# Perceiver layers on eight cores: squares of complex numbers with three products, weights loaded in parts, and the last attention taken batch by batch

## The chip, the cores and the metric

The kernel runs as one program on the eight NeuronCores of one Trainium2 chip. Each core takes two of the sixteen batches, 128 rows of 256 channels, and the cores exchange nothing. The metric is the device time of the slowest core in microseconds (us). The profile shows one execution of the program, on its slowest core; engines are called PE (TensorE), DVE (VectorE), ACT (ScalarE), POOL (GpSimd) and SP (SyncE, which here issues nearly all transfers).

## The reference

Six residual layers work on `x` (16 batches, 64 tokens, 256 channels), three of them with weights called L0 and three L1. `ctx` has 1601 rows of 192 channels for each batch.

```python
x = x + L0_xattn(layernorm(x), ctx)   # 4 heads, top-32 attention on ctx gives c_t; then:
    #   h = layernorm(x)*(1+gate*scale_in) + gate*shift_in     (scale, shift from c_t: "film")
    #   K = 2*Re(sum_n dC[d,n]*exp(dtA[d,n]*l)),  64 states n, 64 lags l
    #   y = irfft(rfft(h)*rfft(K)) + h*D_skip; film again; + GELU feed-forward of 1024; layernorm
x = x + L0_attn(layernorm(x))         # 16 heads, rotary, pages
x = x + L0_ffn(layernorm(x))          # 8 experts, top 2, and a shared one
x = x + L1_xattn(layernorm(x), ctx)   # 16 heads on all 1601 rows
x = x + L1_attn(layernorm(x)):        # 16 heads of 64, 16 memory keys
    dots = mix_heads(q @ k.T, pre_proj);  causal
    dots = those not below the 64th largest of each row;  p = softmax(dots)
    out  = (mix_heads(p, post_proj) @ v) @ Wo + bo
x = x + L1_ffn(layernorm(x))          # relu feed-forward, two layernorms
```

## The kernel before

The program is written by hand, engine by engine, with semaphores. Its stages are lettered: A (top-32 attention of the first layer, and the preparation of the convolution's kernel), B (film, convolution by a discrete Fourier transform written as products, feed-forward), C, D, E, F and G (the five other layers). The order of the work on each engine is the order in which the functions `pe_A`, `act_A`, `dve_A`, `pool_A`, `pe_B` and so on write it; nothing schedules it afterwards. A `wait_ge` on an engine holds up all that is queued behind it on that engine.

What the change touches:

- **Stage A on POOL (`pool_A`).** The 64 lags are built from powers of a complex number of each state and channel: `cmul` makes four products, a difference and a sum. Five of its calls multiply a number by itself. Between the powers stand `prob(r)` for the four units r (two batches with two pairs of heads), which turn exponentials into probabilities; ACT's copy of the scores of unit 2 waits for `prob(0)`, and PE's `mean(r)` for `prob(r)`. At the end POOL scales the two rows of film biases (line 1026) and masks the lag products (`lagprod`, line 1032).
- **Stage A on PE.** After the lag products come `mean(2)`, `film_rows(0)`, `mean(3)`, `film_rows(1)`, `gather(1)` and, in between the small products behind it, the transform of the convolution's kernel, `kernel_dft(n, first, last)` for the halves n of the channels. It accumulates in bank 5, which also holds part of the means, and so waits for these to be copied out (`meanT`).
- **DVE in stage A** looks for the 32 largest scores of the units one after the other (lines 883 and 886) and at the end makes the probabilities of the last unit (`chosen_last`, line 863).
- **Weights.** Region `W1` holds `wB` (film, Fourier tables), then `wB2` (the feed-forward of stage B), later `wD` (the experts) and `wF`. The Fourier table `kdft` and the turned coefficients `coefT` lie where `wB2` goes, so SP loads `wB2` after `kfreq`, the end of the kernel's transform; ahead of it in SP's queue are the twelve pieces of the key stack of batch 0 (`stack(0)`), behind it those of batch 1, and then `wD`, which waits for the end of stage B.
- **Stage E's end on PE.** Four biases for stage F (`causal_bias`) stand between the last sums and the four output products (`out_product`).
- **Stage F.** After the head mixing, ACT takes the exponentials of eight blocks of a batch and then of the other; DVE finds the 64th largest of the two late blocks (of 80 keys, sixteen must go) with both batches in turns; PE mixes both batches' probabilities (`turned_mix`), ACT copies four pieces out, PE multiplies by the values, DVE copies the two outputs, and PE projects them.

PE fills waits with the products of stage E's values (`pe_fill`), a fixed number at each place. A layer's normalisation runs over DVE, POOL (a power, line 381) and DVE.

## Time and profile before

| what | value |
|---|---|
| time, median of two runs | 293.28 us (292.11 and 294.45) |
| time of the profiled execution | 292.21 us |
| its span on the slowest core, core 6 | 290.4 us, mean granted TensorE clock 0.963 |
| core 2, core 7 | 289.6 and 289.2 us, clock 0.963 |
| core 4, core 3 | 284.9 and 282.5 us, clock 0.980 and 0.988 |
| busy on core 6: PE, DVE, ACT, POOL | 89%, 59%, 43%, 29% |
| chain that ended last, by engine | PE 50%, DVE 15%, POOL 11%, ACT 8%, DMA 6% |
| in that chain, the load of `wB2` | 5% |

The profiled execution's time is 1.8 us above the span, which runs from the first to the last instruction of core 6. The clock is the share of full speed that the throttle granted: it has two levels, 0.50 (1.2 GHz) and 1.00 (2.4 GHz), and a mean in between tells how long each of them held. A share of busy time is a mean over seven stages with different limits, so what follows is read stage by stage. A product of 32-bit numbers leaves two records of PE in the trace (x2), since it is made in two passes.

### The profile page before, as it was taken

Reading aid. Unit: us, or ns where it says so; the run is one execution under the profiler, and the core shown is the slowest. Engines: PE = TensorE matmul, PEld = TensorE weight load, DVE = VectorE, ACT = ScalarE, POOL = GpSimd, SP = SyncE. Lnnn points to the kernel's source line nnn. Section 1 sums busy time; section 2 is a strip of 40 time slices with the busy share of each in tenths; the row PEclk is TensorE's granted clock in tenths of the full one; section 3 lists DMA queues with packets and bytes.
Section 4 is the critical chain, followed back from the end, with each engine's and each line's share of the span. In section 5 each row is a group of like instructions: output and inputs, shape, how many; then the busy total and the mean of one; then the engine's idle time right before and its main releaser. Section 6 shows DMA issues by size and latency. Waiting matters only on the chain.

```text
span 290.4 us, 6654 instructions; the slowest of 8 cores (282.5 to 290.4 us)
## 1 busy us (share of the span) xinstructions
PE 257.7 (89%) x2827; PEld 187.1 (64%) x2827; DVE 171.1 (59%) x349; ACT 123.7 (43%) x241; POOL 84.4 (29%) x142
## 2 busy tenths in 40 slices
PE   8899998899899947999899889898999998977982
PEld 8544544466777727877789654675667868746781
DVE  3899999999961230245356347589886130485103
ACT  4256557587431331435321230385656802286030
POOL 2869999999670010110000400000000000042001
PEclk9999999999999995999999995899999999999799
DMA  7999600003908996978020397200000008000000
GB/s 144 263 261 254 246 0 2 1 0 90 276 7 177 193 295 127 197 259 311 16 100 2 108 325 242 42 2 6 2 5 6 5 0 291 2 0 2 0 0 18
DMA packets 11849, 31.07 MB, mean 107 GB/s; under 512 B 3717, under 2 KB 7817, under 8 KB 10795
## 3 DMA queue, kind: packets, MB, share of 16 engines
q1 hardware_dynamic: 11524, 30.37, 38.2%
q8 instruction: 22, 0.36, 0.6%
q10 hardware_dynamic: 296, 0.28, 0.4%
q14 instruction: 7, 0.06, 0.1%
HBM read 25.38 MB, written 0.13 MB: 88 GB/s over the span
## 4 chain that ended last, share of the span: by engine, by line
PE 50%; DVE 15%; POOL 11%; ACT 8%; issue 7%; DMA 6%; SPq 3%; POOLq 0%; ACTq 0%; DVEq 0%
PE PS L1456 5%; PE PS L2010 5%; DMA w_region<-in_wB 5%; PE PS L1508 4%; PE PS L2011 4%; SPq L1927 3%; DVE keys_region L1664 3%; PE PS L1484 3%; ACT keys_region L349 3%; PE PS L580 2%; PE PS L471 2%; ACT z_region L349 2%; PE PS L473 2%; PE PS L1788 2%; PE PS L595 2%
## 5 line engine op out<-in xcount | busy, mean ns | idle before, releaser
L381 POOL TENSOR_TENSOR bn<-bn,mhalf 128x1 f32<-128x1 f32 x10 | 6.0, 603 | 143.6 <-DVE bn L363 143.6
L349 ACT ACTIVATE z_region<-PS 128x256 f32<-128x256 f32 (+11 forms) x40 | 23.1, 615 | 41.8 <-PE PS L390 21.2
L1614 ACT ACTIVATE keys_region<-PS 124x1024 f32<-124x1024 f32 (+1 forms) x28 | 26.4, 962 | 15.9 <-PE PS L1484 15.6
L1664 DVE TENSOR_REDUCE keys_region<-PS 128x1 f32<-128x401 f32 x48 | 25.6, 572 | 6.6 <-PE PS L1456 6.4
L349 ACT ACTIVATE keys_region<-PS 128x400 bf16<-128x400 f32 (+8 forms) x48 | 21.3, 482 | 18.5 <-PE PS L422 10.2
L886 DVE MATCH_REPLACE8 z_region<-z_region 128x1601 f32<-128x1601 f32 x16 | 29.0, 1810 | 0.0
L883 DVE MAX8 z_region<-z_region 128x8 f32<-128x1601 f32 x15 | 27.4, 1827 | 0.4
L349 ACT ACTIVATE values_region<-PS 124x256 f32<-124x256 f32 (+2 forms) x28 | 11.9, 427 | 34.7 <-PE PS L473 32.6
L1456 PE MATMUL PS<-z_region,keys_region 97*64 97x401 bf16 x128 | 22.5, 381 | 2.7 <-DVE keys_region L1670 1.2
L2010 PE MATMUL PS<-z_region,w_region 128*128 128x128 f32 x84 | 18.1, 300 | 5.3 <-DMA w_region<-in_wB 4.8
L1484 PE MATMUL PS<-keys_region,z_region 100*64 100x128 bf16 (+2 forms) x416 | 19.2, 221 | 1.3 <-ACT keys_region L349 1.2
L1484 PEld LDWEIGHTS PS<-keys_region,z_region 100*64 100x64 bf16 (+2 forms) x416 | 15.3, 109 | 4.7 <-ACT keys_region L349 1.9
L2010 PEld LDWEIGHTS PS<-z_region,w_region 128*128 128x128 f32 x84 | 14.2, 212 | 6.1 <-DMA w_region<-in_wB 5.2
L2011 PE MATMUL PS<-z_region,w_region 128*128 128x128 f32 x84 | 17.5, 293 | 0.0
L471 PE MATMUL PS<-wv,z_region 128*124 128x256 f32 (+1 forms) x52 | 16.9, 408 | 0.0
L1508 PE MATMUL PS<-keys_region,values_region 124*17 124x64 f32 (+1 forms) x832 | 16.7, 221 | 0.0
L473 PE MATMUL PS<-wv,z_region 65*124 65x256 f32 (+1 forms) x52 | 16.6, 401 | 0.0
L421 PE MATMUL PS<-z_region,wk 128*128 128x400 f32 (+1 forms) x32 | 14.0, 520 | 0.9 <-ACT keys_region L349 0.8
L1508 PEld LDWEIGHTS PS<-keys_region,values_region 124*17 124x17 f32 (+1 forms) x832 | 12.2, 97 | 3.6 <-issue 2.4
L560 PE MATMUL PS<-z_region 65*128 65x512 f32 (+1 forms) x32 | 13.9, 516 | 0.2 <-DMA z_region<-z_region 0.2
L1456 PEld LDWEIGHTS PS<-z_region,keys_region 97*64 97x64 bf16 x128 | 7.0, 114 | 10.9 <-DVE keys_region L1664 3.8
L2011 PEld LDWEIGHTS PS<-z_region,w_region 128*128 128x128 f32 x84 | 14.0, 210 | 0.0
(335 smaller groups left out, 520.0 us busy)
## 6 DMA issues: line engine op xcount, KB each, us to landing
z_region<-keys_region SPq DMA_DIRECT2D x24, 200.1 KB, 5.5
w_region<-in_wD SPq DMA_DIRECT2D x1, 4008.0 KB, 16.8
w_region<-in_wF SPq DMA_DIRECT2D x1, 3072.0 KB, 14.2
w_region<-in_wB SPq DMA_DIRECT2D x1, 2048.0 KB, 13.4
values_region<-in_wG SPq DMA_DIRECT2D x1, 2048.0 KB, 10.4
z_region<-in_ctx SPq DMA_DIRECT2D x2, 1008.0 KB
w_region<-in_wB SPq DMA_DIRECT2D x1, 1792.0 KB
z_region<-in_wC SPq DMA_DIRECT2D x1, 1412.0 KB, 9.9
```

Source lines behind the costliest of these rows:

```text
L349: return nc.scalar.activation(o, i, ACT.Copy, scale=scale)
L471: mm(o, ctxT[b][:, 0, js], wv1[:, 0, :], start=True, stop=False)
L473: mm(o, ctxT[b][0:CD1 + 1, 1, js], wv1[0:CD1 + 1, 1, :], start=False, stop=True).then_inc(S["values_psum"], 1)
L883: own.step(v.max(t8, src))
L886: last = v.match_replace(rest[q], t8, src, LOW)
L1456: i_ = mm(PS[h * T:(h + 1) * T, piece_bank(s, n), 0:js.stop - js.start], eqz[b][0:97, 2 * p + h, :], ekst[b][0:97, p, js], start=True, sto ...
L1484: i_ = mm(PS[k:k + m, 2 * (g % 2) + i, p * P:(p + 1) * P], ekst[b][0:KR, q, at + k:at + k + m], flat(eqz[b][0:KR, 2 * q:2 * q + 2, :]), st ...
L1508: i_ = mm(PS[to:to + HW + 1, 6 + s % 2, at:at + T], eV[b][0:r, c, 2 * PAIRS * half + h, :], eP[g % RING][0:r, i, h * T:(h + 1) * T], start ...
L1614: nc.scalar.activation(eP[g % RING][0:r, 0:n, :], PS[0:r, 2 * (g % 2):2 * (g % 2) + n, :], ACT.Exp).then_inc(S["E_p"], 1)
L1664: v.tensor_reduce(emx[s % 2][:, n // len(PIECES), n % len(PIECES):n % len(PIECES) + 1], PS[:, piece_bank(s, n), 0:js[1] - js[0]], AXX, ALU ...
L2010: mm(out_, lhs[0], rhs[0], start=True, stop=False)
L2011: return mm(out_, lhs[1], rhs[1], start=False, stop=True)
```

## The change

1. `square` takes the place of `cmul` at the five places where a number is multiplied by itself: three products, a difference and a sum.
2. The two film rows are scaled on ACT, ahead of the first copy of the lag products, and no longer on POOL. The second of these copies comes before ACT's exponentials of the last 32 scores. POOL masks the first half of the lag products without waiting for the last unit's scale (`rowdiag`), and the second half after it.
3. The kernel's transform accumulates in bank 0. Half of it for n=0 stands between `mean(2)` and `mean(3)`, and `film_rows(0)` ahead of both. In stage B the Fourier products run with batch 1 first, since bank 0 is also that of batch 0.
4. `kdft` moves to the end of `W1` and `xf` to the values' region. `wB2` is loaded in two parts: the first (3328 of 4096 columns) after the lag products, ahead of `stack(0)`; the rest, three of the eight chunks of the second product, where all of it stood. `wD` is loaded in two parts as well, its small tables and the gate weights once the inverse transform has read `wB`.
5. At the end of stage E the output products come first and the biases behind them; the last bias goes behind the turning of stage F's input, and six idle products ahead of that are gone.
6. Stage F works by batch: ACT takes the early exponentials of both batches before the late ones, DVE finishes batch 0 before batch 1, PE multiplies batch 0 by its values before the late mix of batch 1, and the values and outputs of batch 0 are copied by ACT, those of batch 1 by DVE.

```diff
+        coefT = Arena(W1, wB2_at).take(D // DB, LB, DB)
+        kdft = Arena(W1, width(W_D) - LB * P).take(LB, P)
+        HIDDEN_READY = 5
+        B2_CUT = width(W_B2[:1]) + HIDDEN_READY * D
+        D_CUT = width(W_D[:4])
...
+            film_rows(pe, mm, 0)
             mean(2)
-            film_rows(pe, mm, 0)
+            kernel_dft(pe, mm, 0, 0, 4)
             mean(3)
             film_rows(pe, mm, 1)
             gather(1)
-            kernel_dft(pe, mm, 0, 0, 2)
+            kernel_dft(pe, mm, 0, 4, 6)
             gathered_turn(1)
-            kernel_dft(pe, mm, 0, 2, 4)
+            kernel_dft(pe, mm, 0, 6, LB)
             context_values()
-            kernel_dft(pe, mm, 0, 4, 6)
+            kernel_dft(pe, mm, 1, 0, 4)
...
+            def square(o, x):
+                tmp = [ctmp[:, i, 0] for i in range(3)]
+                g.tensor_tensor(tmp[0], x[0], x[0], ALU.mult)
+                g.tensor_tensor(tmp[1], x[1], x[1], ALU.mult)
+                own.step(g.tensor_tensor(tmp[2], x[0], x[1], ALU.mult))
+                g.tensor_tensor(o[0], tmp[0], tmp[1], ALU.subtract)
+                own.step(g.tensor_tensor(o[1], tmp[2], tmp[2], ALU.add))
...
-            pool.wait_ge(S["rowdiag"], UNITS)
             for n in range(2):
+                if n:
+                    pool.wait_ge(S["rowdiag"], UNITS)
                 pool.wait_ge(S["lag_raw"], n + 1)
...
+                if c == HIDDEN_READY:
+                    pe.wait_ge(S["kdft_in"], 16 * 2)
                 i_ = mm(o, hid[:, c, :], wB2["w2"][:, c, :], start=False, stop=c == 7)
...
         def pe_F(pe, mm, mm2):
-            idle_products(mm, 3, 6)
             pe.wait_ge(S["xn"], XN.index("F") + 1)
             pe_turn(pe, 0, xn).then_inc(S["x_tp"], 1)
+            causal_bias(mm, 7)
...
+            pe.wait_ge(S["F_early"], 1)
+            pe.wait_ge(S["F_late"], B)
+            turned_mix(0, range(LATE))
+            pe.wait_ge(S["F_p"], 1)
+            turned_mix(0, range(LATE, 8))
+            pe.wait_ge(S["F_early"], 2)
+            turned_mix(1, range(LATE))
+            heads(0)
+            pe.wait_ge(S["F_p"], 2)
+            turned_mix(1, range(LATE, 8))
+            heads(1)
...
+            for r in range(3):
+                for i in range(2):
+                    smallest(0, r, i)
+            for i in range(2):
+                smallest(1, 0, i)
+            keep(0, 0)
+            keep(0, 1)
+            smallest(1, 1, 0)
+            inverse(0)
+            smallest(1, 1, 1)
+            normalised(0)
...
+            sp.wait_ge(S["lag_psum"], 2)
+            load(wB2_all[:, 0:B2_CUT], ins["wB2"][:, 0:B2_CUT], "wB2_in")
             sp.wait_ge(S["cx_psum"], 2)
             stack(0)
             sp.wait_ge(S["kfreq"], 1)
-            load(wB2_all, ins["wB2"], "wB2_in")
+            load(wB2_all[:, B2_CUT:], ins["wB2"][:, B2_CUT:], "kdft_in")
...
             stack(1)
+            sp.wait_ge(S["wC_in"], 16)
+            sp.wait_ge(S["B_y_psum"], 1)
+            load(wD_all[:, 0:D_CUT], ins["wD"][:, 0:D_CUT], "wC_in")
             sp.wait_ge(S["B_out"], 1)
-            load(wD_all, ins["wD"], "wD_in")
+            load(wD_all[:, D_CUT:], ins["wD"][:, D_CUT:], "wD_in")
```

SP's queue at the end of stage A; `keys_region` pieces are those of `stack(0)`, and each row names the semaphores that it waits for. Before:

```order
L1927 DMA z_region<-in_wC 128x2824 [waits maskbias,powers]
L1927 DMA z_region<-keys_region 32x2x1601 [waits cx_psum]
L1927 DMA z_region<-keys_region 32x2x1601 x11
L1927 DMA w1_region<-in_wB2 128x4096 [waits kfreq]
L1927 DMA z_region<-rows 1x8x1601 [waits made,cx_out]
```

And in the changed kernel:

```order
L1984 DMA z_region<-in_wC 128x2824 [waits maskbias,powers]
L1984 DMA w1_region<-in_wB2 128x3328 [waits lag_psum]
L1984 DMA z_region<-keys_region 32x2x1601 [waits cx_psum]
L1984 DMA z_region<-keys_region 32x2x1601 x11
L1984 DMA w1_region<-in_wB2 128x768 [waits kfreq]
L1984 DMA z_region<-rows 1x8x1601 [waits made,cx_out]
```

The larger part of `wB2` has moved ahead of the twelve pieces and waits for the lag products instead of the kernel's transform; 768 columns stay at the old place.

PE from the end of stage A to the Fourier products of stage B, line 495 before (499 now) being the kernel's transform, 497 (501) its row of `D_skip`, 1057 (1073) the film products and 1066 (1083) the Fourier products of the rows. Before:

```order
L495 MATMUL PS<-values_region,w1_region 128x128 x2
L1057 MATMUL PS<-w1_region,z_region 128x512 [waits B_ct]
L1057 MATMUL PS<-w1_region,z_region 128x512
L495 MATMUL PS<-values_region,w1_region 128x128 x2
L497 MATMUL PS<-rows,w1_region 128x128
L495 MATMUL PS<-values_region,w1_region 128x128 [waits meanT,kdft_in,lagprod]
L495 MATMUL PS<-values_region,w1_region 128x128 x7
L497 MATMUL PS<-rows,w1_region 128x128
L1066 MATMUL PS<-w1_region 128x256 [waits xf]
```

And in the changed kernel:

```order
L499 MATMUL PS<-values_region,w1_region 128x128 [waits lag_raw,kdft_in,lagprod]
L499 MATMUL PS<-values_region,w1_region 128x128 x3
L1073 MATMUL PS<-w1_region,z_region 128x512 [waits B_ct]
L1073 MATMUL PS<-w1_region,z_region 128x512
L499 MATMUL PS<-values_region,w1_region 128x128 x4
L501 MATMUL PS<-rows,w1_region 128x128
L1083 MATMUL PS<-values_region,w1_region 128x256 [waits xf]
```

Six products of the transform that stood behind the film product now stand ahead of it, and four are left behind it instead of ten; the wait for the means (`meanT`) has become one for the copy of the lag products (`lag_raw`).

PE at the end of stage E, from the last sums on; line 1584 before (1603 now) is `causal_bias`, 1523 (1543) `sum_rows`, 1530 (1550) `out_product` with two products each, 386 the idle products and 390 (394) the turning of stage F's input. Before:

```order
L1584 MATMUL PS<-w1_region,first 128x320 [waits E_max,wF2_in]
L1523 MATMUL PS<-keys_region,wE 128x128 [waits E_acc]
L1584 MATMUL PS<-w1_region,first 128x320
L1530 MATMUL PS<-w1_region,keys_region 64x256 [waits E_o,wo1_in]
```

And its end:

```order
L1584 MATMUL PS<-w1_region,first 128x320
L1530 MATMUL PS<-w1_region,keys_region 64x256 [waits E_o]
L1530 MATMUL PS<-w1_region,keys_region 64x256
L1584 MATMUL PS<-w1_region,first 128x320
L386 MATMUL PS<-ones 128x128 x6
L390 MATMUL PS<-first,xn 128x128 [waits xn]
```

And in the changed kernel, from the last output product on:

```order
L1550 MATMUL PS<-w1_region,keys_region 64x256 [waits E_o]
L1550 MATMUL PS<-w1_region,keys_region 64x256
L1603 MATMUL PS<-w1_region,first 128x320 [waits E_max,wF2_in]
L1603 MATMUL PS<-w1_region,first 128x320 x2
L394 MATMUL PS<-first,xn 128x128 [waits xn]
L394 MATMUL PS<-first,xn 128x128
L1603 MATMUL PS<-w1_region,first 128x320
```

The last output product now waits for `E_o` alone, with no bias ahead of it; three biases follow it, and the fourth stands behind the turning, where nothing stood.

## Rows read from the trace of the kernel before

**Rows 1.** Chain that ended last, stages A and B: start us, us, what

```profile
40.18 2.99 POOL z_region L980
43.19 1.57 ACT z_region L349 x2
...
97.18 13.41 DMA w_region<-in_wB
```

**Rows 2.** PE's timeline, stage B: start, us, engine, line, op, [idle before, releaser]

```profile
105.26 0.60 PE L473 MATMUL PS<-wv,z_region 65*124 65x256 f32 x2
110.64 0.79 PE L2010 MATMUL PS<-z_region,w_region 128*128 128x128 f32 x2 [4.78 <-DMA w_region<-in_wB]
...
116.64 0.69 PE L1090 MATMUL PS<-rows,ones 1*128 1x256 f32 x2
```

**Rows 3.** Stretches: us, busy (x) PE, PEld, DVE, ACT, POOL; PEclk, DMA share, GB/s

```profile
75.20:101.00 25.80, 25.80 (x238) 19.99 (x239) 11.85 (x18) 6.30 (x15) 7.89 (x6) 1.00 0.67 154
110.70:115.00 4.30, 4.30 (x20) 4.30 (x21) 0.00 (x0) 0.55 (x3) 0.00 (x0) 0.50 0.61 128
241.00:248.30 7.30, 7.25 (x64) 7.22 (x64) 0.69 (x1) 1.19 (x2) 0.00 (x0) 1.00 0.66 242
269.00:272.00 3.00, 3.00 (x7) 2.46 (x8) 0.00 (x0) 0.00 (x0) 0.00 (x0) 0.50 0.00 0
```

**Rows 4.** POOL's and ACT's timelines in stage A

```profile
31.23 0.46 POOL L957 TENSOR_TENSOR values_region<-z_region 128x128 f32<-128x128 f32 x1
...
81.28 4.76 POOL L1032 TENSOR_TENSOR values_region<-values_region,first 128x1024 f32<-128x1024 f32 x2 [3.92 <-DVE z_region L857]
...
77.23 1.02 ACT L349 ACTIVATE values_region<-PS 128x1024 f32<-128x1024 f32 x1 [2.14 <-PE PS L622]
```

**Rows 5.** DVE's timeline at the end of stage A

```profile
79.58 1.19 DVE L863 SCALAR_TENSOR_TENSOR z_region<-z_region 128x992 f32<-128x992 f32 x1
...
82.56 1.56 DVE L368 SCALAR_TENSOR_TENSOR w_region<-xn,bn,gains 128x256 f32<-128x256 f32 x1
```

**Rows 6.** PE's timeline of core 7, start of the feed-forward of stage B

```profile
108.62 0.80 PE L2010 MATMUL PS<-z_region,w_region 128*128 128x128 f32 x2 [3.30 <-DMA w_region<-in_wB]
```

**Rows 7.** SP's queue: start, us of issuing, what, x pieces

```profile
104.37 15.67 SPq L1927 DMA_DIRECT2D z_region<-keys_region  x12
123.73 0.35 SPq L1927 DMA_DIRECT2D w_region<-in_wD  x1
```

**Rows 8.** Transfers by issue: KB, median us from issue to landing

```profile
w_region<-in_wD SPq DMA_DIRECT2D x1, 4008.0 KB, 16.8
```

**Rows 9.** DVE's and PE's timelines, stages C and D

```profile
135.19 1.23 DVE L1255 TENSOR_TENSOR keys_region<-PS,keys_region 128x1024 f32<-128x1024 f32 x1
...
147.29 0.36 PE L2010 MATMUL PS<-w_region,z_region 128*128 128x8 f32 x2 [0.56 <-ACT z_region L349]
```

**Rows 10.** PE's and DVE's timelines at the end of stage E

```profile
235.71 0.81 PE L1584 MATMUL PS<-w_region,first 128*128 128x320 f32 x2
236.45 1.08 PE L1530 MATMUL PS<-w_region,keys_region 113*64 113x256 f32 x4
...
234.34 0.29 DVE L1689 TENSOR_TENSOR keys_region<-keys_region 113x128 f32<-113x128 f32 x1
```

**Rows 11.** Stage F: PE's groups by line, then ACT's and PE's timelines

```profile
L1764 PE MATMUL PS<-z_region 128*80 128x128 f32 x32 | 4.0, 277 | 2.6 <-POOL z_region L2078 2.6
...
264.11 2.83 ACT L349 ACTIVATE z_region<-PS 80x512 f32<-80x512 f32 x3 [0.77 <-PE PS L1764]
...
266.07 2.09 PE L1783 MATMUL PS<-z_region 80*64 80x64 f32 x64
268.94 5.40 PE L1788 MATMUL PS<-z_region 128*128 128x256 f32 x16 [0.79 <-DVE z_region L1876]
```

**Rows 12.** Stretch 166 to 190 us on two cores, columns as in rows 3

```profile
166.00:190.00 24.00, 20.74 (x340) 13.34 (x338) 19.18 (x38) 10.96 (x19) 0.00 (x0) 1.00 0.55 152
...
166.00:190.00 24.00, 20.79 (x152) 12.72 (x152) 14.73 (x30) 6.22 (x13) 0.85 (x1) 0.79 0.67 200
```

171 lines of the change are left out of this document (87 added, 84 removed).

## The prediction

> **What bounds the kernel now.** I read the chain that ended last first, because busy shares mix seven stages. Its longest single piece is a load: the feed-forward weights of stage B, issued at 97.18 and landing 13.41 us later [rows 1]. PE's timeline shows what that does: PE has nothing to do from about 105.8 on, and its first feed-forward product starts at 110.64 after 4.78 us of waiting for that load [rows 2]. The stretches then tell the second half of the price: from 110.7 to 115.0 the granted clock is 0.50, so the products after the wait run at 1.2 GHz [rows 3]. Ahead of that, from 75.2 to 101.0, PE is busy for 25.80 of 25.80 us [rows 3]; there only an earlier start or less work on PE can help, not another order. What sets that start is POOL: its `prob(0)` ends at 43.17, ACT's copy of the scores follows at once, and PE's chain hangs on it [rows 1].
>
> **The change part by part.** The sum is made against the profiled execution, 292.21 us with a span of 290.4.
>
> *Squares.* A product of 128x128 on POOL lasts 0.46 us, spaced by about 0.41 [rows 4]. Two of the five squares stand ahead of `prob(0)`, so it comes 0.8 us earlier, and with it ACT's copy, the key products, `mean(0)` and all that PE does behind it. The other three squares make POOL another 1.2 us earlier, where PE is already the later one: nothing. DVE's search for the largest scores does not move: it is one unbroken row up to 79.58 [rows 5], and its last scale, which POOL awaited too, allows `mean(3)` only from about 81.2 [rows 4]. This is where the moved pieces count. PE would come to `mean(3)` at about 80.9 and stand until 81.2; with four transform products (about 1.0 us, eight records) in front it arrives at 81.8 and does not wait, and these products are missing later, in a stretch that is full. So the 0.8 us survive. Bounds: 0, if something holds PE up in the stretch, and 1.1, if the few small gaps around the gather close too. I take **0.8**.
>
> *Film rows on ACT.* ACT was idle for 2.14 us ahead of its first copy of the lag products [rows 4]. Two instructions over 512 elements of one partition have no row there; the same copy of 1024 elements takes 1.02 us [rows 4], so the two are between 0.4 and 2.0 us, and fit the gap: nothing. Without that gap they would delay `film_rows(0)` and `lagprod` by their length.
>
> *Lag products earlier.* POOL masks a half in 2.38 us (two in 4.76) and began at 81.28, after DVE's last scale [rows 4]. Now the first half runs from about 77.3 to 79.7. On DVE an instruction over 256 elements that ran inside POOL's 81.28 to 86.04 took 1.56 us, while one over 992 elements outside took 1.19 [rows 4, 5]. So if the first half slips past 79.6, `chosen_last` is held and `mean(3)` with it; by the times above they touch by 0.1 us, and PE is not there before 81.8. I count nothing and keep 1.0 us as the bound. The Trainium skill (SBUF — State Buffer, "Who interferes with whom") puts it more sharply: a DVE instruction with two operands in SBUF blocks against a GpSimd instruction that reads SBUF, and the one that was issued first holds the shared ports for the whole of it. By that rule alone the early mask is a risk of up to its 2.38 us; 0.6 us of slack on PE stand against it.
>
> *`wB2` in parts.* The first part no longer waits for `kfreq` nor for twelve pieces of stack, only for the lag products, at about 78. 3328 of 4096 columns at the old rate (13.41 us for all) are 10.9 us, so it lands near 89 or, if the load ahead of it still runs, a little over 90: some 15 us before it is needed. The second part is issued where all of it was, near 97. Even if it took the 13.41 us of the whole, it would land at 110.6; the sixth chunk of the second product is wanted at about 111. So the wait of 4.78 us goes. The first product is 32 records; in stage F 64 records take 7.25 us at clock 1.00 [rows 3], so 32 take 3.6, against the 6.00 between 110.64 and 116.64 [rows 2]. If the gap is gone, the clock has no reason to fall, and 2.4 us go as well. Together **7.15**. What is late next: the layernorm's turn, from which PE now goes on at once. Lower bound 5.6: core 7 waited 3.30 [rows 6], and with the same 2.4 this is what a core with a shorter wait gains.
>
> *What comes earlier by 8 us.* The stack of batch 1 is issued in 15.67 us from 104.37 on [rows 7], while the 2 MB of `wB2` were in flight. Now it starts near 103.5 and ends by 119 even at that pace; DVE wants it at 135.19 [rows 9] less 8, at 127. `wD` was issued at 123.73, took 16.8 us and was wanted at 147.29 [rows 7 to 9], 6.8 us after landing. Issue and need both move by 8 us, and its first part is issued before; nothing. The wait for `B_y_psum` that SP has in front is long over when SP gets there, and behind it stands only the second part.
>
> *End of stage E.* The last output product started at 236.45, behind a bias of 0.7 us, though DVE had its operand at 234.63 [rows 10]. In the new order it waits for that operand alone. `sum_rows`, from which the operand comes, now stands behind an output product (1.08) instead of a bias (0.81) [rows 10], so the operand is 0.3 us later: the product starts at 235.0, a gain of 1.45. The three biases, 0.8 us each at most, stand beside the normalisation that follows, in place of one bias and the idle products. The fourth stands behind the turn, where PE waits 0.56 us for ACT anyway [as in rows 9], and may cost 0.1. I take **1.4**, between 1.0 and 1.8.
>
> *Stage F by batch.* POOL and ACT have batch 0's early blocks 0.6 us sooner. DVE gives batch 0 some 1.5 us sooner, at about 262.5, but batch 1, which is last, still near 264.1, where ACT's copies began [rows 11]: DVE's work is the same. From there to the projection it was 4.8 us: three copies on ACT, 0.94 each, then the heads, 1.05 a batch, then DVE's copy [rows 11]. Now PE, once batch 0 is there, has its late mix (4 of 32 records of 4.0 us), batch 1's early mix (12, 1.5) and heads(0) (1.05) before it can turn to batch 1's late mix: 262.5 + 0.5 + 1.5 + 1.05 = 265.6. Then 0.5 for the mix, 0.94 for one copy, 1.05 for the heads, 0.7 for DVE's copy and some 0.2 of semaphores: 269.0, against 268.94. Two copies fewer in the chain, and a batch of heads more. I take **0**, within 0.7 either way. The projection then runs 5.40 us, part of it at clock 0.50 [rows 3, 11]; I leave that as it is.
>
> Sum: 0.8 + 7.15 + 1.4 + 0 = 9.35 us, span 281.0, time 282.9. The profiled execution is 1.1 us below the median of the two runs and agrees with the lower one; from the median it would be 283.9. I forecast **283.0**.
>
> **Rivals.**
> *The low clock of stage E is gone on the slow cores.* Core 6 has a mean clock of 0.79 between 166 and 190 us, core 4 has 1.00 [rows 12]: 10 us at the half level, 5 us lost. The change does nothing there, but everything arrives 8 us earlier. Three cores had it, so on all three it is unlikely to vanish: 0.12, and 278.
> *The clock of stage B's feed-forward stays low* though the wait is gone: 282.9 + 2.4 = 285.3. Against it: the clock was 1.00 up to 101.0 under the same work [rows 3]. 0.08.
> *The weights are still waited for*, because the first part is held up or the second is late: 282.9 + 7.15 = 290. Against it are the 15 us of margin. 0.06.
> *The clock falls in stage F's first products,* since six idle products are gone: 64 records at 0.215 us (20 in 4.30 at clock 0.50) instead of 7.25 are 6.5 us more [rows 3], 289.4. For it: the layernorm's hole. Against it: three biases fill most of that hole. 0.05. The Trainium skill (TensorE: Matmul & The Clock Gate, "HAM oscillation — how this bites in real kernels") has the rule behind it: gaps in which PE waits let the clock fall, and what follows starts slow; it would keep the idle products.
> *Slower than before:* the low clock of stage E holds on for longer. Each us at 0.50 costs half a us where PE is the bound; the gain of 9.35 is eaten when it holds 19 us longer than its 10 us, and 295 is reached at 24 us. It never gave way so late on any core here: 0.03.
>
> **How the numbers follow.** The forecast has 0.66, and with its terms at their low ends (0, 5.6, 1.0, -0.7) and the median's 1.1 it reaches 287.4, at their high ends about 281. The first rival takes the range down to 278; the clock rival lies inside. I give 278 to 287.4, which leaves out the last three rivals, 0.14. About 2% (5.9 us) is what a measurement of this kernel can tell from no change: faster than 287.4 are the forecast and the first two rivals, 0.86; the two near 290 are no change, 0.11; slower 0.03.
>
> **What would show it.** The row of PE's first feed-forward product without a wait for a load, and clock 1.00 in that stretch; B's end 8 us earlier; `mean(3)` directly behind the transform products; the last output product of stage E waiting for DVE; F's projection as long after F's first product as before. I am wrong if PE waits for `wB2` or `wD` all the same, or if a low clock turns up in a stage that had none.

## The result and the profile after

The change makes the kernel faster by 2.9%: the ratio of the times is 0.971, with a 95% interval from 0.966 to 0.976. Against the 292.1 us of the kernel before (median of ten executions) this is 283.6; forecast were 283.0, in a range from 278.0 to 287.4. The plain median of the changed kernel is 286.85 us (twelve executions, 282.65 to 305.18; two more on record took 283.88 and 318.87), 5.3 us less than before, since in eight of the twelve a pair of neighbouring cores had a mean granted clock of 0.85 to 0.95, in the profiled one cores 2 and 3, which ran at 0.81 from 235 us on; the ratio leaves these eight out, and the rows below are those of core 7, the slowest of the other six cores.

The cores of the profiled execution (span, mean granted clock):

```profile
core 2: 285.1 us, clock 0.945
...
core 5: 275.1 us, clock 0.997
...
core 7: 281.3 us, clock 0.975
```

Core 7 needs 9.1 us less than core 6 did before (290.4). The two can be compared, as both had the low clock (0.50) at the start of stage E and in stage F's projection, and neither ran at 0.81. Stage B on PE comes first, as in [rows 2] (start, us, engine, line, operation; in brackets the idle time before and what ended it):

```profile
103.84 0.60 PE L477 MATMUL PS<-wv,z_region 65*124 65x256 f32 x2
104.28 0.38 PE L2072 MATMUL PS<-z_region,w_region 128*128 128x128 f32 x2
...
107.94 0.69 PE L1107 MATMUL PS<-rows,ones 1*128 1x256 f32 x2
```

No bracket stands at 104.28: PE goes from the last value product straight into the feed-forward, and its 32 records take 3.66 us instead of 6.00. The stretches of core 7 (us, PE busy and instructions, granted clock, DMA share, GB/s) show why, beside [rows 3]:

```profile
104.30:107.90 3.60, 3.60 (x33) 1.00 0.73 141
164.80:175.20 10.40, 10.38 (x41) 0.52 0.67 190
...
232.00:260.00 28.00, 23.99 (x257) 1.00 0.10 42
259.80:265.00 5.20, 5.20 (x16) 0.67 0.01 3
```

The clock of the feed-forward is 1.00 where it was 0.50. It is still at the lower level at the start of stage E and in stage F's projection; between 232 and 260 us, where six idle products are gone, it is 1.00. The loads of `wB2` and the pieces of the key stack in SP's queue, which answer to [rows 7]:

```profile
77.69 0.35 SPq L1984 DMA_DIRECT2D w_region<-in_wB  x1
86.61 9.48 SPq L1984 DMA_DIRECT2D z_region<-keys_region  x12
96.14 0.58 SPq L1984 DMA_DIRECT2D w_region<-in_wB  x1
96.82 5.61 SPq L1984 DMA_DIRECT2D z_region<-rows  x4
102.95 11.17 SPq L1984 DMA_DIRECT2D z_region<-keys_region  x12
```

The profile's list of DMA issues gives 9.9 us to landing for the first (1664 KB) and 8.9 for the second (384 KB). So they land at 87.6 and 105.0, 16.7 us ahead of the first product and some 6 ahead of the sixth chunk of the second.

Stage A on all engines, beside [rows 4, 5]:

```profile
73.66 0.70 ACT L353 ACTIVATE rows<-rows,gate 1x512 f32<-1x512 f32 x1
74.27 0.80 ACT L804 ACTIVATE rows<-rows,ones,gate 1x512 f32<-1x512 f32 x1
77.01 2.07 POOL L1048 TENSOR_TENSOR values_region<-values_region,first 128x1024 f32<-128x1024 f32 x1 [4.58 <-ACT values_region L353]
...
79.19 1.19 DVE L873 SCALAR_TENSOR_TENSOR z_region<-z_region 128x992 f32<-128x992 f32 x1
...
80.30 1.16 PE L499 MATMUL PS<-values_region,w_region 128*128 128x128 f32 x8
...
81.38 0.83 PE L584 MATMUL PS<-z_region 128*64 128x64 f32 x21
```

The film rows take ACT 1.4 us and end before the first lag product can be copied. POOL's first mask ends at 79.08, 0.11 us before DVE starts on the last scores, which take the 1.19 us that they took before. PE goes from the transform products to `mean(3)` at 81.38 without a wait.

The end of stage E on PE, as in [rows 10]:

```profile
225.01 0.49 PE L1543 MATMUL PS<-keys_region,wE 113*128 113x128 f32 x2
225.42 1.09 PE L1550 MATMUL PS<-w_region,keys_region 113*64 113x256 f32 x8
226.87 1.08 PE L1550 MATMUL PS<-w_region,keys_region 113*64 113x256 f32 x4 [0.35 <-DVE keys_region L1708]
227.88 1.88 PE L1603 MATMUL PS<-w_region,first 128*128 128x320 f32 x6
230.47 0.44 PE L394 MATMUL PS<-first,xn 128*128 128x128 f32 x2 [0.71 <-DVE xn L370]
```

The last output product waits for DVE and nothing else. And stage F, as in [rows 11], the normalised late probabilities (L1910) and POOL's early ones (L2140) among them:

```profile
251.76 0.99 POOL L2140 TENSOR_TENSOR z_region<-z_region 128x480 f32<-128x480 f32 x1
252.00 0.94 DVE L1910 TENSOR_TENSOR z_region<-z_region 128x160 f32<-128x160 f32 x1
...
252.99 1.97 PE L1783 MATMUL PS<-z_region 128*80 128x128 f32 x16 [1.00 <-DVE z_region L1910]
...
253.90 0.32 DVE L1910 TENSOR_TENSOR z_region<-z_region 128x160 f32<-128x160 f32 x1
...
254.89 1.15 PE L1794 MATMUL PS<-z_region 80*64 80x64 f32 x32
...
255.97 0.66 PE L1783 MATMUL PS<-z_region 128*80 128x128 f32 x4
...
257.75 1.15 PE L1794 MATMUL PS<-z_region 80*64 80x64 f32 x32 [1.11 <-ACT z_region L353]
```

PE does the heads of batch 0 (254.89) ahead of the late mix of batch 1 (255.97), although DVE had finished that batch at 254.22, and then the heads of batch 1 wait for ACT's copy of that mix.

**Where the 9.1 us came from.** The stretches between the same events on PE, core 6 before and core 7 after; where no load is waited for and the clock is 1.00, they agree to some hundredths between the cores of a kernel (but for the third row, which is 0.3 to 0.4 us longer on cores 4 and 6 of the changed kernel; see e4):

| from, to | before | after | difference |
|---|---|---|---|
| start of the span, POOL's first product for the powers | 18.92 | 18.54 | -0.38 |
| that product, `prob(0)` | 21.22 | 20.29 | -0.93 |
| `prob(0)`, PE's lag products | 35.00 | 34.99 | -0.01 |
| lag products, end of B's first feed-forward product | 41.50 | 34.12 | -7.38 |
| from there to the turn of E's input | 49.38 | 49.39 | 0.01 |
| E's turn, last product of its attention | 66.33 | 66.74 | 0.41 |
| from there to the turn of F's input | 7.70 | 6.40 | -1.30 |
| F's turn, first product | 1.00 | 1.00 | 0 |
| F's first product, its projection | 27.89 | 28.31 | 0.42 |
| from there to the end of the span | 21.46 | 21.52 | 0.06 |

The first row is the start of the core, which varies between cores in both kernels, and the sixth is the low clock of stage E, which the sum of the prediction left as it was. The fifth holds stages C and D: `wD` in parts and the stack of batch 1 cost and gain nothing.

### The profile page after: what moved, and what is told of

Same layout as the page of the kernel before. It is cut to its first block, busy times and chain, and to the rows that moved or that the text cites. A ratio compares the mean times of both kernels' runs of the same rounds, so it can differ in the third digit from the quotient of the medians.

```text
span 285.1 us, 6634 instructions; the slowest of 8 cores (275.1 to 285.1 us)
## 1 busy us (share of the span) xinstructions
PE 259.5 (91%) x2815; PEld 188.1 (66%) x2815; DVE 171.1 (60%) x351; ACT 124.8 (44%) x243; POOL 79.6 (28%) x135
## 4 chain that ended last, share of the span: by engine, by line
PE 56%; DVE 18%; POOL 9%; issue 7%; ACT 6%; DMA 1%; POOLq 0%; DVEq 0%; ACTq 0%
PE PS L1476 5%; PE PS L1528 4%; PE PS L2072 4%; PE PS L2073 4%; DVE keys_region L1683 3%; PE PS L1504 3%; ACT keys_region L353 3%; PE PS L584 2%; PE PS L475 2%; PE PS L1814 2%; PE PS L477 2%; PE PS L599 2%; ACT z_region L353 2%; PE PS L499 2%; POOL bn L385 1%
## 5 line engine op out<-in xcount | busy, mean ns | idle before, releaser
L353 ACT ACTIVATE z_region<-PS 128x256 f32<-128x256 f32 (+11 forms) x40 | 22.8, 604 | 44.3 <-PE PS L394 21.5
L353 ACT ACTIVATE keys_region<-PS 128x400 bf16<-128x400 f32 (+8 forms) x48 | 21.3, 482 | 17.4 <-PE PS L426 9.4
L1476 PE MATMUL PS<-z_region,keys_region 97*64 97x401 bf16 x128 | 21.8, 368 | 3.1 <-DVE keys_region L1689 1.5
L2072 PE MATMUL PS<-z_region,w_region 128*128 128x128 f32 x84 | 16.8, 283 | 0.0
L1528 PE MATMUL PS<-keys_region,values_region 124*17 124x64 f32 (+1 forms) x832 | 16.7, 220 | 0.0
L2073 PE MATMUL PS<-z_region,w_region 128*128 128x128 f32 x84 | 16.6, 280 | 0.0
L561 PE MATMUL PS<-z_region 128*128 128x512 f32 (+1 forms) x32 | 13.8, 512 | 0.0
L2072 PEld LDWEIGHTS PS<-z_region,w_region 128*128 128x128 f32 x84 | 13.1, 196 | 0.7 <-issue 0.5
```

Of the source, the lines that this page charges most:

```text
L353: return nc.scalar.activation(o, i, ACT.Copy, scale=scale)
L1476: i_ = mm(PS[h * T:(h + 1) * T, piece_bank(s, n), 0:js.stop - js.start], eqz[b][0:97, 2 * p + h, :], ekst[b][0:97, p, js], start=True, sto ...
L1528: i_ = mm(PS[to:to + HW + 1, 6 + s % 2, at:at + T], eV[b][0:r, c, 2 * PAIRS * half + h, :], eP[g % RING][0:r, i, h * T:(h + 1) * T], start ...
L2072: mm(out_, lhs[0], rhs[0], start=True, stop=False)
L2073: return mm(out_, lhs[1], rhs[1], start=False, stop=True)
```

## The experiments

Twelve kernels were run. In each, the stretches of the table above were read on all eight cores of the profiled execution. A ratio is to the kernel before, measured beside the run, with its 95% interval; where it says none, the record has no ratio. The median is that of all executions.

| run | ratio | median us | lag products to end of first feed-forward product | cores with a low clock at E's start | E's attention to F's turn | F to projection |
|---|---|---|---|---|---|---|
| before | 1 | 292.1 | 39.20 to 41.50 | 3 | 7.70 | 27.90 |
| after | 0.971 [0.966, 0.976] | 286.85 | 34.12 | 6 | 6.40 | 28.32 |
| e1 | 0.990 [0.987, 0.992] | 291.17 | 40.69 to 42.49 | 4 | 6.40 | 28.32 |
| e2 | 0.987 [0.970, 1.003] | 291.14 | 38.49 to 39.64 | 5 | 6.40 | 28.31 |
| e3 | 0.962 [0.956, 0.967] | 285.62 | 34.12 | 4 | 6.40 | 27.90 |
| e4 | 0.973 [0.962, 0.984] | 285.75 | 34.12 | 8 | 6.40 | 28.31 |
| e5 | 0.988 [0.984, 0.993] | 287.84 | 34.22 | 6 | 7.70 | 27.90 |
| e6 | none | 288.68 | 34.12 | 7 | 7.70 | 28.32 |
| e7 | 0.971 [0.959, 0.983] | 285.40 | 34.12 | 7 | 6.40 | 27.16 |
| e8 | 0.972 [0.962, 0.982] | 284.67 | 34.12 | 0 | 6.40 | 28.32 |
| e9 | 0.962 [0.954, 0.970] | 281.14 | 34.12 | 0 | 6.40 | 27.17 |
| e10 | 0.965 [0.959, 0.970] | 281.56 | 34.12 | 0 | 6.40 | 27.16 |
| e11 | none | 295.10 | 39.41 to 41.89 | 0 | 7.70 | 27.90 |
| e12 | 0.963 [0.954, 0.972] | 281.59 | 34.12 | 0 | 6.40 | 27.17 |

Where no range stands the cores agree within 0.05 us (but for one core of e5 with 28.03 in the last column). F's column is that of cores at clock 1.00; on cores at 0.81 it was 28.6 to 31.1. A core counts in the fifth column if it needs over 64 us from E's turn to its last attention product: those take 65.2 to 68.4, the others 62.4 to 63.6.

**e1: `wB2` whole, at its old place.**

```diff
-            sp.wait_ge(S["lag_psum"], 2)
-            load(wB2_all[:, 0:B2_CUT], ins["wB2"][:, 0:B2_CUT], "wB2_in")
...
-            load(wB2_all[:, B2_CUT:], ins["wB2"][:, B2_CUT:], "kdft_in")
+            load(wB2_all, ins["wB2"], "wB2_in")
```

> The changed kernel with wB2 loaded whole behind stack(0) again, all else as changed. My theory: the early first part is worth the wait and the clock behind it, 7.2 us. PE's first feed-forward product waits again for a load, 4 to 5.5 us, and its 32 records take 6.0 us instead of 3.66 because the clock is 0.50 behind the wait; the time is 7.2 us above the changed kernel's 283.6, so about 290.8 (ratio to the kernel before 0.99 to 1.00). Rival: most of the gain comes from everything ahead of the load being earlier (the transform of the convolution's kernel, the film rows); then the wait is under 2 us, the clock stays at 1.00, and the time is below 287.

PE's timeline on core 0:

```profile
108.47 0.80 PE L2068 MATMUL PS<-z_region,w_region 128*128 128x128 f32 x2 [4.48 <-DMA w_region<-in_wB]
...
115.00 0.69 PE L1107 MATMUL PS<-rows,ones 1*128 1x256 f32 x2
```

and a stretch of it:

```profile
108.50:114.00 5.50, 5.50 (x26) 0.50 0.52 101
```

The wait is back (4.48 us here, 5.40 on core 5), and the clock is 0.50 behind it; the 32 records take 5.16 to 6.53 us on the eight cores. The end of the feed-forward comes 6.6 to 8.4 us later after the lag products than in the changed kernel, 7.3 in the mean, and the time is 291.17. The rival is out.

**e2: the same, with PE kept at work during the wait.**

```diff
+            idle_products(mm, 2, 18)
             pe.wait_ge(S["wB2_in"], 16)
```

> As the run before, with 18 products of ones on PE (0.27 us each, 4.8 us) ahead of its wait for wB2. It separates the two halves of the term. My theory: the wait itself stays (the first feed-forward product starts as late as without them, within 0.4 us), but PE never pauses, so the clock stays at 1.00 and the 32 records take 3.7 us instead of 6.0: 2.4 us faster than the run before, about 288.4. Rival: the clock falls for another reason, for instance the traffic of the load or the time of the stage; then the records take 6.0 us and the time is that of the run before, 290.8.

Core 0 again, its timeline and a stretch:

```profile
104.42 4.18 PE L390 MATMUL PS<-ones 128*128 128x128 f32 x36
109.32 0.49 PE L2069 MATMUL PS<-z_region,w_region 128*128 128x128 f32 x2 [0.71 <-DMA w_region<-in_wB]
...
113.08 0.69 PE L1108 MATMUL PS<-rows,ones 1*128 1x256 f32 x2
```

```profile
109.30:113.10 3.80, 3.78 (x33) 1.00 0.40 73
```

The load lands as late as ever, but the clock is 1.00 and the records take 3.76 us on every core. The stretch from the lag products is 39.27 us in the mean of the cores, against 41.45 in e1 and 34.12 in the changed kernel. So the 7.3 us of the term are 5.15 of waiting and 2.2 of clock, and the clock falls because PE stands still, not because the load is under way. The time itself does not show the 2.2 us: five cores had the low clock of stage E in its profile against four in e1, and a pair was at 0.81.

**e3: stage F as before**, with both batches in turns; the functions are those of the kernel before.

> The changed kernel with stage F's mixing, exponentials, search and heads for both batches in turns, as before; the end of stage E and the last bias as changed. On cores with full clock the changed kernel needs 28.31 us from stage F's first product to its projection and the kernel before 27.89. Theory from the traces: stage F by batch costs 0.4 us, and this run has 27.9 again; the time is 283.2. Theory of the prediction: the two orders are equal (0, within 0.7). Rival: the difference of 0.4 comes from the end of stage E (last bias behind the turn), and this run has 28.3 as well.

All eight cores took 27.89 to 27.91 us from F's first product to the projection, those of the changed kernel at full clock 28.31 or 28.32. Stage F by batch costs 0.42 us, and the end of stage E has no part in it. The ratio, 0.962, is lower by more than these 0.4 us would make it; in this profile four cores had the low clock of stage E, not six, and the two intervals touch.

**e4: four products at the squares.**

```diff
-            square(wp[1], wp[0])
+            cmul(wp[1], wp[0], wp[0])
...
-            square(part(big, 4), part(big, 2))
+            cmul(part(big, 4), part(big, 2), part(big, 2))
```

> The changed kernel with four products at the five squares. Theory: the 0.8 to 1.0 us that PE is earlier from the lag products on comes from the two squares ahead of the first unit's probabilities; here PE's lag products start at 75.1 instead of 74.2, the feed-forward of stage B 0.8 to 1.0 us later, and the time is 284.5 (0.9 us more). Rival: it comes from the order on PE, and the lag products start later but the small gaps close, so that the feed-forward starts at the same time as in the changed kernel, within 0.2 us.

From POOL's first product to `prob(0)` it takes 21.2 to 21.3 us again instead of 20.3, and five cores start the lag products between 73.96 and 75.12. The other three start them at 76.2 to 76.7. On core 6, PE's first row behind its wait for ACT, whose copies wait for `prob(0)`, and a stretch:

```profile
45.17 0.34 PE L434 MATMUL PS<-keys_region,minus 128*128 128x400 bf16 x1 [1.99 <-ACT keys_region L353]
```

```profile
44.00:52.00 8.00, 6.78 (x61) 0.79 0.01 2
```

PE stands still for 1.99 us there, and the clock behind is at the lower level for a while, which makes 1.55 us more on these cores. This happened on 5 of the 32 cores of the four kernels with four products (before, e4, e5, e11), with pauses of 1.37 to 1.99 us; other cores of these kernels paused up to 1.83 us and kept the clock. On the 80 cores of the ten kernels with three products it never happened; the longest such pause on a core of the changed kernel is 0.52 us, in all ten 1.05 us. So the squares bring `prob(0)` 0.93 us forward on every core and take away, beside that, a fall of the clock that some cores suffer. PE does not get the whole of it everywhere: on 59 of these 80 cores the lag products follow `prob(0)` by the same 35.0 us as before, and on 21 they come 0.1 to 0.9 us later than that (cores 4 and 6 of the changed kernel: 35.30 and 35.36), since there ACT is still at its copies of keys when `prob(0)` ends. The time (285.75, with a ratio of 0.973 beside 0.971) does not resolve 0.9 us.

**e5: the load in parts alone, in the kernel before.** Its difference to the kernel before is the placing of `kdft`, `coefT` and `xf`, the two loads and the wait at the sixth chunk, as in the diff of the change.

> The kernel before with one part of the change alone: the Fourier table at the end of W1, and wB2 loaded in two parts, the first behind the lag products. Theory: this part needs none of the others. PE's first feed-forward product waits for no load, its 32 records take 3.66 us at clock 1.00, and the feed-forward ends 34.2 us after PE's first lag product on every core, where the kernel before takes 39.3 to 41.5: 7.2 us, a ratio of 0.975. Rival: without the earlier lag products and film rows the second part comes too late, so that PE waits in the middle of the second product, and less than 5 us are gained, ratio above 0.982.

PE's timeline on core 0, whose lag products start at 74.09:

```profile
104.64 0.39 PE L2016 MATMUL PS<-z_region,w_region 128*128 128x128 f32 x2
...
108.30 0.69 PE L1092 MATMUL PS<-rows,ones 1*128 1x256 f32 x2
```

There is no wait for the load, and the feed-forward ends 34.22 us after the lag products on every core: the part needs none of the others, and all the rest of the change adds 0.10 there. Yet the ratio is 0.988 and not 0.975. Six cores had the low clock in stage E where the profile of the kernel before had three, and the slowest core (286.1 us) began its lag products at 77.68, with the low clock of e4 and a late start. The stretch gained what was said; stage E took some of it back.

**e6: the end of stage E as before** (the four biases between the output products, none behind the turn, six idle products ahead of it).

> The changed kernel with the end of stage E as before: four biases between the output products, none behind the turn, six idle products ahead of it. Theory: the term of 1.4 is 1.3; from the last product of stage E's attention to the end of the last output product it takes 5.18 us instead of 3.88, on each core, stage F's first product follows the turn by 1.00 us as before, and the time is 284.9. Rival: the bias behind the turn costs what the end gains, and the turn of stage F's input is then at most 0.6 us later than in the changed kernel.

From the last attention product to F's turn 7.69 to 7.70 us instead of 6.40, on every core: 1.30. F's first product follows the turn by 1.00 in both, and F takes 28.32 with the idle products as without. The time (288.68; 284.9 was expected) adds nothing to this: cores 0 and 1 ran at 0.81 from 238 us on in the profiled execution.

**e7: two lines of stage F exchanged.**

```diff
-            heads(0)
             pe.wait_ge(S["F_p"], 2)
             turned_mix(1, range(LATE, 8))
+            heads(0)
```

> The changed kernel with two lines of PE's stage F exchanged: the late mix of batch 1 (0.66 us) ahead of the heads of batch 0 (1.15 us). Theory: stage F by batch lost 0.4 us because the heads of batch 0 stand in front of that mix, while DVE had its operand 1.7 us before; ACT's last copy, for which the heads of batch 1 wait 1.11 us, then starts 1.0 us earlier. From stage F's first product to the projection 27.25 us instead of 28.31, that is 0.65 less than the kernel before. Rival: the heads of batch 0 now stand behind the mix and ACT's copies are the bound; then 28.0 to 28.3, no gain.

PE's timeline on core 0:

```profile
249.17 2.41 PE L1783 MATMUL PS<-z_region 128*80 128x128 f32 x20 [1.00 <-DVE z_region L1910]
251.51 2.42 PE L1794 MATMUL PS<-z_region 80*64 80x64 f32 x64
```

The 20 products of the mixes run in one row, and the heads of both batches (64) follow without a wait for ACT. 27.16 us on the six cores at full clock, 1.16 less than the changed kernel and 0.74 less than the kernel before. The gain by batch is there; the order on PE had used it up. The ratio is that of the changed kernel (0.971), since the slowest cores are others: seven had the low clock of stage E in this profile, and cores 2 and 3 ran at 0.81.

**e8: five products in the gaps at the start of stage E.**

```diff
             for n in range(NM):
...
+                idle_products(mm, 3, {4: 3, 6: 1, 8: 1}.get(n, 0))
                 scores_piece(0, n)
```

> The changed kernel with five products of ones on PE between the first score products of stage E, where PE waits for DVE (three in the gap of 0.82 us, one in each of the next two of 0.37 us). On six of eight cores of the changed kernel's profile the clock falls to 0.50 there, for 7 to 11 us, and turn to last attention product takes 65.2 to 67.2 us instead of 62.5. Theory: the gaps let the clock fall; filled, every core takes 62.5 to 63.1, and the slowest core, and with it the time, is some 4 us shorter: 279.5. Rival: the gaps do not decide (two cores with the same gaps kept the clock), and several cores still take 65 to 67; the time stays at 283.6 or is 0.3 longer.

Three stretches of core 6 and, below, two of core 4:

```profile
164.00:175.00 11.00, 9.75 (x92) 1.00 0.69 165
175.00:178.40 3.40, 3.40 (x62) 0.50 0.00 0
232.00:255.00 23.00, 21.36 (x190) 0.82 0.00 1
```

```profile
164.00:175.00 11.00, 10.09 (x86) 1.00 0.89 259
232.00:255.00 23.00, 19.45 (x199) 1.00 0.07 30
```

At the start of stage E the clock stays at 1.00 on all eight cores, as the theory said, and they take 62.6 to 63.6 us (62.5 and 63.0 on the two cores of the changed kernel that kept the clock). Core 6 had a fall of 3.4 us later in the stage, behind 175.0, and is the one with 63.6. The time does not follow (0.972). In the profiled execution cores 2, 3, 6 and 7 ran at the clock of 0.81 from some 232 us on and ended at 280.9 to 282.9, the other four at 275.0 to 277.7.

**e9, e10, e12: e7 and e8 together,** e10 with seven products in stage F as well, e12 with the three products of the first gap alone.

> The changed kernel with the exchange in stage F and the five products in the gaps at stage E's start together. Each alone did on every core what its theory said (27.16 us from stage F's first product to the projection; 63 us from stage E's turn to its last attention product), yet neither time moved, since other cores set it: those with a low clock in stage E in the one, two pairs of neighbouring cores at a granted clock of 0.81 from about 230 us on in the other. Theory: the two add up on every core that keeps its clock, 273.5 to 276 us of span there, and the time, set by pairs at 0.81 in some executions, is 280 (ratio 0.958). Rival: the fed stage E makes the 0.81 of neighbouring cores more frequent, what is gained in E is given back behind 230 us, and the time is 283 again.

> As the run before, with seven more products of ones in stage F, four ahead of the first turned mix (PE waits 1.17 us there) and three ahead of the late mix of batch 0 (1.00 us). Theory: the projection of stage F, which ran at a low clock on three of six cores of the changed kernel (5.4 us instead of 3.7), is at full clock on every core that is not one of a pair at 0.81; where the run before has that already, nothing changes, and the time is the same within 0.5 us. Rival: the products hold up the mixes, or more products bring more cores to 0.81; then it is 1 us or more slower than the run before.

> The changed kernel with the exchange in stage F, and products of ones only in the first gap of stage E's start (three in 0.82 us), the two gaps of 0.37 us left as they are. Theory: the longest gap decides; every core takes 63 us again, as with all three filled, and the time is 280 (ratio 0.96). Rival: the sum of the gaps decides, so that some cores, between one and four of eight, fall to 0.50 again and take 65 us or more, and the time is 282.5.

e9's profiled execution had no pair at 0.81: 277.55 us, all eight cores between 273.7 and 275.7. Of its seven executions two were like that (277.55, 278.25), the other five, each with one or two pairs of neighbouring cores at a mean clock of 0.96 to 0.97, at 281.1 to 282.0. The seven products of e10 changed nothing: F takes 27.16, and the projection has a low clock on core 5 there, on core 7 in e9. In e12 PE's timeline on core 0 reads:

```profile
162.59 0.94 PE L390 MATMUL PS<-ones 128*128 128x128 f32 x6
163.48 0.53 PE L1476 MATMUL PS<-z_region,keys_region 97*64 97x401 bf16 x4
164.38 0.53 PE L1476 MATMUL PS<-z_region,keys_region 97*64 97x401 bf16 x4 [0.37 <-DVE keys_region L1690]
```

With three products in the longest gap and the two gaps of 0.37 us left, no core of eight fell. By the reckoning at the end of the next section only three of these eight (1, 2 and 7) would have fallen without the products, so that this rests on three cores. By their ratios (0.962 to 0.965, against 0.971 with an interval that overlaps) these three are at least as fast as the changed kernel; by the core they look faster, though these executions are from several chips: the median span over all cores of all executions at hand is 286.25 us before (31 executions), 280.0 after (14), and 275.05 for e9 (7).

**e11: the products of e8 in the kernel before.**

> The kernel before with the five products of ones in the gaps at the start of stage E alone. It asks what the low clock there cost before the change, which the prediction's first rival priced at 5 us on the slow cores. Theory: with the gaps filled every core takes about 63 us from stage E's turn to its last attention product, where three of eight took 66.3 to 66.9, the slowest cores lose 4 us and the time is 288 (ratio 0.985); so the low clock has nothing to do with when the stage starts. Rival: in the kernel before, whose stage E starts 8 us later, the clock falls for another reason, and several cores still take over 65 us; the time does not move.

All eight cores took 62.4 to 63.6 us, so the products do their work in the kernel before too. That the start of the stage has nothing to do with the fall is not shown by this, as no core fell here; the end of the next section has it otherwise. Of the run's executions two are at 289.4 and 289.9, near the 288 expected, and the other two, at 300.3 and 316.8, had cores with a mean clock of 0.81 to 0.89.

## Why the prediction was right, and where it was not

**The weights.** 7.15 forecast; 7.28 measured on the core that set the time (41.50 to the 34.22 of e5). Both halves are shown apart: 5.15 for the wait and 2.2 for the clock in e2, where 4.78 and 2.4 stood. The landing times came out too (87.6 for "near 89", 105.0 well ahead of 111). The lower bound of 5.6 was too high: cores 0, 1, 3 and 5 needed only 39.2 to 39.6 us before and gained 5.0 to 5.4. It added the 2.4 us of core 6 to the short wait of core 7; on those four cores the records behind the wait took 5.2 to 5.4 us, so that the clock cost them 1.5 to 1.7. They did not set the time.

**Squares.** 0.8 forecast, 0.93 measured at `prob(0)`, and all of it at PE's lag products on six cores of eight: each of the two gave 0.46 us and not the spacing of 0.41. The lower bound, something that holds PE up, showed on cores 4 and 6, which lost 0.3 to 0.4 of it to ACT's copies (e4). That the pause ahead of PE's lag products could cost clock on some cores was not seen; row 43.19 of [rows 1] was read as a link of a chain, not as a pause of PE.

**Film rows, lag products, margins.** Nothing was forecast and nothing lost: 0.10 us gained in all. The early mask missed DVE's last scores by 0.11 us where they were to touch by 0.1. The Trainium skill's rule (SBUF — State Buffer, "Who interferes with whom") so had no chance to show in stage A, but it shows in stage F. DVE's product of 160 elements took 0.94 us while POOL multiplied (251.76 to 252.75), and 0.32 for batch 1 when POOL was done (0.88 to 0.95 and 0.32 to 0.33 on the eight cores); before, two of them took 0.55 together at 263.58, after POOL's end. The rule names just this pair, a DVE instruction with two operands in SBUF and a GpSimd one that reads SBUF, and the trace agrees.

**End of stage E.** 1.4 forecast, 1.30 on every core.

**Stage F.** 0 forecast, within 0.7; it lost 0.42. The steps up to the heads of batch 0 came out as written: DVE finished batch 0 21.5 us after F's first product (262.5 in the text), and these heads ended 24.6 us after it (265.6). What failed is the rest of that line, "0.5 for the mix, 0.94 for one copy, ... and some 0.2 of semaphores", 3.39 us in all: from the start of that mix (255.97) to the projection (259.78) it is 3.81, with 0.66 for the mix, 1.02 for the copy (below), 1.15 for the heads, 0.69 for DVE's copy and 0.29 for the four hand-overs between PE, ACT and DVE. The difference is the 0.42 that was lost.

```profile
256.67 1.02 ACT L353 ACTIVATE z_region<-PS 80x512 f32<-80x512 f32 x1 [1.03 <-PE PS L1783]
```

And the step that mattered was in the text but not seen: PE "has ... heads(0) before it can turn to batch 1's late mix". This order was taken as given; e7 shows it to be the 1.16 us between a loss and a gain.

**The sum.** 9.35 us forecast; the terms measured are 0.93 + 7.28 + 0.10 + 1.30 - 0.42 = 9.19, and the slowest core outside the pair at 0.81 went from 290.4 to 281.3. By the ratio it is 8.5 us. That the sum comes so close is in part luck: the misses of its terms (0.13, 0.13 and 0.10 too little, 0.10 and 0.42 too much) nearly cancel, and the start of the core (-0.38) and the low clock of stage E (+0.41) do so in the table above.

**The rivals.** *The low clock of stage E.* "The change does nothing there" was right as to the work, but the cores that suffer it went from three to six in the profiles, which fits a median core that gained only 6.25 us. The work is the same, but the moment is not, and that decides (see below). That it cost 5 us was a little high: 62.5 to 63.0 us against 65.2 to 67.2. Near its 278 us is e9 (277.55 and 278.25) in the executions without a pair at 0.81, which has the 1.16 us of the exchange in stage F as well. *Stage B's clock stays low* and *the weights are still waited for*: neither, on any core of the profile. *The clock falls in stage F's first products, since six idle products are gone:* it did not (1.00 from 232 to 260 us, and e6 the same with them), so the rule of the Trainium skill beside it (TensorE: Matmul & The Clock Gate, "HAM oscillation — how this bites in real kernels") was applied in the wrong place. Where it speaks of waits for a load that let the clock fall, the runs bear it out in stage B (waits of 4.5 to 5.4 us in e1, clock 0.50 behind them; clock 1.00 in e2). In stage E the clock fell behind gaps of at most 0.82 us, in which PE waits for DVE. *Slower:* no sign of it.

**Which cores lose the clock at the start of stage E.** The gaps do not tell: core 5 of the changed kernel has those of 0.17 and 0.82 us that core 7 has ahead of its fall, and kept the clock. The traces note each change of a core's clock, and they do tell. On all six cores of the changed kernel that fell, the fall came 160.43 us after the first note of the clock on that core; E's turn came 150.9 to 153.2 us after that note, so that the fall lies 7.3 to 9.5 us behind the turn. On cores 5 and 6 the turn came at 150.1 and 150.3, and the same 160.43 us end 10.3 and 10.1 us behind it, when the last of the gaps of 0.37 us (8.4 us behind the turn) is past. The kernel before shows the same with 167.25 us: 7.4 to 7.7 us behind the turn on the three cores that fell, 9.8 to 10.7 on the five that did not. So what sets the cores apart is when the gaps come, counted from that note, and a microsecond decides. The change shifts that moment, since it shortens what lies ahead, and that six cores fell after it and three before needs no other cause; no run moved the start of the stage alone to test this.

**What is not settled.** What brings cores to 0.81: it was seen with and without the added products, in both kernels, so that the rival of e9, a gain in stage E given back behind 230 us, is neither shown nor ruled out.

## What to carry to other kernels

A load that PE waits for costs twice, once for the wait and once for the lower clock of the products behind it; cutting the load so that its first part has no late precondition takes both away, and products of no use in the gap take away the second. Gaps well under a microsecond at a stage's start are worth looking at core by core, since the same program loses 2 to 5 us there on some cores and nothing on others, and the slowest core sets the time. When work is split by batch, PE's order should put what another engine waits for ahead of what nobody waits for.

## What the runs showed of the hardware

The granted clock fell to 0.50 at the start of stage E on 50 of the 72 cores of the nine kernels that leave its gaps empty (none longer than 0.82 us), on every one of them 7.3 to 9.5 us behind E's turn, and on none of the 40 of the five kernels that fill at least the longest gap (e8 to e12). In e8, e9, e10 and e12 the turn of 19 of the 32 cores came 150.9 to 153.2 us after the first note of the clock, where the cores of the changed kernel fell. A shorter fall, of 3.4 us, came on three of the 40 some 18 us behind the turn (core 6 of e8, core 5 of e9, core 6 of e11), and these took 63.4 to 63.6 us all the same.

Beside the levels 0.50 and 1.00 that were named ahead of the prediction the traces show a third, 0.81, from 232 to 242 us on. Eight of the fourteen profiles have it: on one pair of neighbouring cores in six of them (cores 0 and 1 in the kernel before, 2 and 3 in the changed one), on cores 2, 3, 6 and 7 in e8, and on cores 0 to 3, the whole of one die, in e12. The Trainium skill (TensorE: Matmul & The Clock Gate, "Seeing it yourself") tells of a limiter that takes a whole die to 13/16 of the clock when three of its cores run dense products. The level agrees, 0.81; the extent agrees in e12 alone, as in the seven others two cores of a die had it while the other two had not.

The stretches that no clock and no load disturbs are nearly the same on all cores: the 49.4 us from the end of B's first feed-forward product to the turn of E's input differ by 0.02 us on the eight cores of the changed kernel, and parts of a change can be priced in them to a tenth of a microsecond when the time of the whole is uncertain by one per cent.
